# Combine weights in two parts, and another start of the first expert tile, in an attention and mixture-of-experts layer

## The diff under test

There are three parts. (1) The combine weights of the first eleven tiles (`SEEN = T - 5`) are worked out ahead: GpSimd subtracts their highest logits between two steps of the last norms, ScalarE takes the exponentials, VectorE does four operations behind `last_x()`, and ScalarE's DMA queue stores the result behind the tokens; the weights of the last five tiles go the old way, in smaller operations, and the gather waits for both stores. (2) The turned rows of the first expert tile are copied to `xT[0]` by ScalarE and no longer by VectorE. (3) TensorE works out the address of the first tile's expert weights ahead of that tile's turn, and does six unused matmuls and no longer ten before its first product.

```diff
@@ sync @@
-            sp.wait_ge(s["comb_ok"], 4)
-            sp.dma_start(xd.rearrange("(t p) d -> p t d", p=P)[:, :, D:XD], r_comb[:, :, :]).then_inc(s["comb_in"], 16)
+            sp.wait_ge(s["comb_ok"], 3)
+            sp.dma_start(xd_comb[:, SEEN:T, :], r_comb[:, SEEN:T, :]).then_inc(s["comb_in"], 16)
@@ gpsimd @@
+            def shifts(some, found):
+
+                pool.wait_ge(s["rt"], found)
+                first = r_m8[:, some, 0:1].to_broadcast([P, some.stop - some.start, E])
+                pool.tensor_tensor(r_tmp[:, some, :], logit[:, some, :], first, ALU.subtract).then_inc(s["shifts_ok"], 1)
...
             remainder(T - 3)
+            shifts(slice(0, SEEN), RT_SEEN)
             norms(T - 1, 1)
             remainder(T - 2)
             remainder(T - 1)
...
+            shifts(slice(SEEN, T), RT_TOP)
+            pool.wait_ge(s["rt_exp"], 2)
             pool.wait_ge(s["rt"], RT_CUM)
...
-            pool.wait_ge(s["comb_in"], 16)
+            pool.wait_ge(s["comb_in"], 32)
             pool.wait_ge(s["rt"], RT_SLOT)
@@ scalar @@
+            def exponentials_of(some, n):
+
+                act.wait_ge(s["shifts_ok"], n)
+                act.activation(r_ex[:, some, :], r_tmp[:, some, :], ACT.Exp).then_inc(s["rt_exp"], 1)
...
             token_out(T - 3)
+            exponentials_of(slice(0, SEEN), 1)
             logits_kept(T - 2)
...
             token_out(T - 1)
-            act.wait_ge(s["shifts_ok"], 1)
-            act.activation(r_ex[:, :, :], r_tmp[:, :, :], ACT.Exp).then_inc(s["rt_exp"], 1)
+            act.wait_ge(s["rt"], RT_COMB)
+            act.dma_start(xd_comb[:, 0:SEEN, :], r_comb[:, 0:SEEN, :]).then_inc(s["comb_in"], 16)
+            exponentials_of(slice(SEEN, T), 2)
...
             for u in range(2):
                 split_weights(u)
+
+            act.wait_ge(s["xT_ps"], 1)
+            act.activation(xT[0].rearrange("p a c -> p (a c)"), ps_x16[:, 0:512], ACT.Copy).then_inc(s["xT_ok"], 1)
@@ tensor @@
                 if q == -2:
                     registers_for(0)
+                    first_place.append(block_byte(before_of[0], E))
...
                     if q == -1:
-                        spin(10)
+                        spin(6)
                     if live(1):
-                        up_first = block_byte(up, E)
+                        up_first = first_place[0] if q == -1 else block_byte(up, E)
                         pe.wait_ge(s["xT_ok"], q + 2)
@@ vector @@
             last_x()
+            dve.wait_ge(s["rt_exp"], 1)
+            link(v.tensor_reduce(r_sum[:, early], r_ex[:, early, :], AX_X, ALU.add))
+            link(v.reciprocal(r_rs[:, early], r_sum[:, early]))
+            link(v.scalar_tensor_tensor(out=r_p[:, early, :], in0=r_ex[:, early, :], scalar=gate2[:, 0:1],
+                                        in1=r_m16[:, early, :], op0=ALU.mult, op1=ALU.mult))
+            link(v.tensor_tensor(r_comb[:, early, :], r_p[:, early, :], inverse(early), ALU.mult))
+            assert done[0] == RT_COMB
             top_two(late)
...
-            dve.wait_ge(s["rt_exp"], 1)
-            link(v.tensor_reduce(r_sum[:, :], r_ex[:, :, :], AX_X, ALU.add))
-            link(v.reciprocal(r_rs[:, :], r_sum[:, :]))
+            dve.wait_ge(s["rt_exp"], 2)
+            link(v.tensor_reduce(r_sum[:, late], r_ex[:, late, :], AX_X, ALU.add))
+            link(v.reciprocal(r_rs[:, late], r_sum[:, late]))
...
             def moe(q, k, live):
                 n, m = k % 2, (k + 1) % 2
-                if live(2) and q + 1 < FULL:
+                if live(2) and 0 < q + 2 and q + 1 < FULL:
                     tokens_in_place(q, n)
```

More of the change, by code:

```diff
@@ L58, in flamingo_layer @@
     LATE = T - 4
+    SEEN = T - 5
     UNITS = 4 * E
@@ L75, in flamingo_layer @@
     xd_v = xd.rearrange("(t p) d -> t p d", p=P)
+    xd_comb = xd.rearrange("(t p) d -> p t d", p=P)[:, :, D:XD]
     out_rows = out.rearrange("b s d -> (b s) d")
@@ L322, in norm_call, with inverse @@
             return u // 2 if u < LATE else u - LATE // 2
+        def inverse(some):
+            return r_rs[:, some].rearrange("p (t o) -> p t o", o=1).to_broadcast([P, some.stop - some.start, E])
         def tile_count(eng):
@@ L448, in _ @@
                 sp.wait_ge(s[f"xd_out{n}"], 16 * ((T - n + 2) // 3))
-            sp.wait_ge(s["comb_in"], 16)
+            sp.wait_ge(s["comb_in"], 32)
             sp.wait_ge(s["out_in"], 16 * T)
@@ L573, in _ @@
             remainder(T - 1)
[L575 to L578, removed]
+            shifts(slice(SEEN, T), RT_TOP)
+            pool.wait_ge(s["rt_exp"], 2)
             pool.wait_ge(s["rt"], RT_CUM)
-            pool.tensor_scalar(r_p[:, :, :], r_ex[:, :, :], gate2[:, 0:1], None, ALU.mult).then_inc(s["comb_ok"], 1)
+            late = slice(SEEN, T)
+            pool.tensor_scalar(r_p[:, late, :], r_ex[:, late, :], gate2[:, 0:1], None, ALU.mult).then_inc(s["comb_ok"], 1)
             pool.wait_ge(s["comb_ok"], 1)
-            pool.tensor_tensor(r_p[:, :, :], r_p[:, :, :], r_m16[:, :, :], ALU.mult).then_inc(s["comb_ok"], 1)
+            pool.tensor_tensor(r_p[:, late, :], r_p[:, late, :], r_m16[:, late, :], ALU.mult).then_inc(s["comb_ok"], 1)
             pool.wait_ge(s["rt"], RT_INVERSE)
             pool.wait_ge(s["comb_ok"], 2)
-            pool.tensor_tensor(r_comb[:, :, :], r_p[:, :, :],
-                               r_rs[:, :].rearrange("p (t o) -> p t o", o=1).to_broadcast([P, T, E]), ALU.mult)\
-                .then_inc(s["comb_ok"], 2)
+            pool.tensor_tensor(r_comb[:, late, :], r_p[:, late, :], inverse(late), ALU.mult).then_inc(s["comb_ok"], 1)
             pool.wait_ge(s["o_ps"], T)
@@ L1150, in b2_of @@
                     .bitcast(F16)
+            first_place = []
             def register(t):
@@ L1389, in last_x @@
                     .then_inc(s["x2_last"], 1)
-            early, late = slice(0, T - 5), slice(T - 5, T)
+            early, late = slice(0, SEEN), slice(SEEN, T)
             top_two(early)
+            assert done[0] == RT_SEEN
             residual(T - 1)
@@ L1572, in _ @@
             expert_steps(moe, 2, 1)
-RT_TOP, RT_CUM, RT_INVERSE, RT_FIRST, RT_HOT, RT_ROWS, RT_ORDER = 6, 9, 11, 18, 23, 28, 34
-RT_SLOT, RT_LIST, RT_PREV, RT_PLACES = 38, 41, 45, 46
+RT_SEEN, RT_COMB = 2, 8
+RT_TOP, RT_CUM, RT_INVERSE, RT_FIRST, RT_HOT, RT_ROWS, RT_ORDER = 10, 13, 15, 22, 27, 32, 38
+RT_SLOT, RT_LIST, RT_PREV, RT_PLACES = 42, 45, 49, 50
 TURN_AT = 2
```

## The computation

```python
gate_logits = einsum('bsh,eh->bse', layernorm(x), gate_w)
gate_probs = softmax(gate_logits)
top_v, top_i = top_k(gate_probs, 2)
comb_w = einsum('bsk,bske->bse', top_v, one_hot(top_i))
for e in range(8):
    h = silu(einsum('bsh,hf->bsf', x, w1[e]) + b1[e])
    y = einsum('bsf,fh->bsh', h, w2[e]) + b2[e]
    out = out + y * comb_w[..., e:e+1]
x = x + tanh(g_ffn) * out
```

## The kernel as it stood

| what | value |
|---|---|
| median of three runs | 355.63 us (355.14 to 356.22) |
| the profiled execution: its time | 353.75 us |
| its span in the trace | 352.0 us |
| TensorE matmuls busy | 323.4 us (92%) |
| VectorE busy | 268.2 us (76%) |
| GpSimd busy | 209.0 us (59%) |
| ScalarE busy | 173.6 us (49%) |
| chain that ended last | PE 65%, DVE 17%, DMA 8%, issue 4% |
| mean granted TensorE clock | 0.978 |

### Profiler output for the unedited kernel

How to read it: one execution, slowest core, us unless ns; L and a number is a source line. 1 busy time by engine, 2 the same in 40 slices (tenths; PEclk the granted TensorE clock), 3 DMA queues, 4 the chain that set the end, 5 groups by cost and what they waited for, 6 DMA issues and landing times.

```text
span 352.0 us, 11437 instructions
## 1 busy us (share of the span) xinstructions
PE 323.4 (92%) x3490; PEld 266.7 (76%) x3490; DVE 268.2 (76%) x626; ACT 173.6 (49%) x488; POOL 209.0 (59%) x226
## 2 busy tenths in 40 slices
PE   7798899999898899999999999999999999999930
PEld 7467788888797887888888888888888887778710
DVE  4769999999978877878787788877887785665620
ACT  2452355555466357565656555565656633343400
POOL 3486889996763260747557566576574774662330
PEclk9999999999999899999999999999999999999985
DMA  7799999998999420233223323243232423241220
GB/s 245 237 347 422 401 421 401 416 401 327 354 382 386 133 69 19 34 62 47 48 34 62 62 32 63 35 63 48 47 47 48 63 37 57 40 67 23 32 21 12
DMA packets 31406, 53.23 MB, mean 151 GB/s; under 512 B 4834, under 2 KB 25554, under 8 KB 29300
## 3 DMA queue, kind: packets, MB, share of 16 engines
q0 software_dynamic: 9408, 26.63, 29.7%
q1 hardware_dynamic: 18036, 22.51, 18.0%
q10 hardware_dynamic: 3904, 3.33, 2.8%
HBM read 42.29 MB, written 10.17 MB: 149 GB/s over the span
## 4 chain that ended last, share of the span: by engine, by line
PE 65%; DVE 17%; DMA 8%; issue 4%; POOL 2%; ACT 1%; ACTq 0%; SPq 0%; POOLq 0%; DVEq 0%
PE ps L1115 29%; PE ps L1129 16%; PE ps L1132 8%; DVE ps L1295 5%; DMA tokens_split<-xn 3%; DVE sel L1291 3%; PE ps L1143 2%; PE ps L1137 2%; DVE w_parts L1291 2%; DMA sel<-near_rows,win_near 2%; DMA w_parts<-in_L_xattn_Wkv 2%; DVE xs L1327 1%; PE ps L1131 1%; PE ps L1136 1%; PE ps L951 1%
## 5 line engine op out<-in xcount | busy, mean ns | idle before, releaser
L1115 PE MATMUL ps<-sel,w_parts 128*128 128x128 f16 x1776 | 141.4, 219 | 0.9 <-issue 0.9
L1115 PEld LDWEIGHTS ps<-sel,w_parts 128*128 x1776 | 119.3, 98 | 26.0 <-issue 1.6
L843 ACT ACTIVATE sel<-ps,b1T 128x128 f32<-128x128 f32 x296 | 84.3, 368 | 92.1 <-PE ps L1115 91.9
L618 POOL DMA_INDIRECT out<-sel x37 | 63.1, 1705 | 84.5 <-DVE sel L1569 71.3
L1129 PE MATMUL ps<-w_parts,sel 128*128 x259 | 96.3, 379 | 0.2
L1132 PE MATMUL ps<-w_parts,sel 128*128 x259 | 70.6, 273 | 0.0
L610 POOL DMA_INDIRECT sel<-tokens_split,sel x37 | 45.8, 1237 | 15.9 <-DMA tokens_split<-xn 9.3
L1524 DVE SCALAR_TENSOR_TENSOR sel<-sel 128x512 f16<-128x512 f32 x74 | 51.3, 693 | 2.5
L1510 DVE SCALAR_TENSOR_TENSOR w_parts<-w_parts (+1 forms) x32 | 39.0, 1220 | 8.4 <-issue 6.9
L1522 DVE TENSOR_SCALAR sel<-sel 128x512 f16<-128x512 f32 x74 | 33.7, 455 | 8.6 <-ACT sel L843 8.1
L605 POOL TENSOR_TENSOR sel<-sel 128x1 f32<-128x1 f32 x37 | 39.2, 1058 | 1.6 <-PE ps L1143 1.6
(11 more groups left out here) (225 smaller groups left out, 462.1 us busy)
## 6 DMA issues: line engine op xcount, KB each, us to landing
w_parts<-in_L_ffn_w SPq DMA_DIRECT2D x16, 1024.0 KB, 13.5
out<-xs SPq DMA_DIRECT2D x16, 128.0 KB, 9.9
tokens_split<-xsplit ACTq DMA_DIRECT2D x13, 128.0 KB, 6.0
xs<-in_x ACTq DMA_DIRECT2D x2, 512.0 KB, 7.5
xs<-in_x SPq DMA_DIRECT2D x2, 512.0 KB, 5.8
near_rows<-w_parts SPq DMA_DIRECT2D x4, 256.0 KB, 9.6
sel<-tokens_split,sel POOLq DMA_INDIRECT x37, 3.6
out<-sel POOLq DMA_INDIRECT x37
```

The lines of the kernel that those rows point to most:

```text
L618: pool.indirect_dma_start(out_rows, bass.IndirectOffsetOnAxis(slot_row[:, at(q - 1)], 0), y_sb[(k + 3) % 4], None, compute_op=ALU.add).the ...
L843: act.activation(h32[n][:, c * P:c * P + P], ps_h[n][:, c * P:c * P + P], ACT.Silu, bias=biases[:, c:c + 1], scale=1.0 / (X_SCALE * W_SCALE))\
L1115: mm = pe.matmul(ps_h[n][:, c * P:c * P + P], w, xx, start=(i == 0), stop=(i == len(products) - 1))
```

## Expected

The store of the combine weights, then the first gather, then TensorE were taken to bound the kernel. 0.27 + 0.29 + about 0.1, some 0.7 us of 355.63, gave 354.95 us, 8 times in 10 between 354.0 and 356.1.

## On the chip

Run time stayed within half a per cent, down by 0.42%.

The changed kernel takes 354.07 us (353.07 to 354.17, six runs) where the kernel before takes 355.31 us (354.72 to 356.22, six runs): the ratio is 0.9958, with a 95% interval from 0.9941 to 0.9975. The medians differ by 1.24 us, 0.35%; the ratio, which takes all runs, makes it 0.42%, some 1.5 us.

A forecast was written before the change was run, and what follows sets the result against it.

The forecast's parts named there:

- the store and the first gather behind it: Between attention and experts: combine-weight store, 9.31 us, landing about 120.1, then first gather, 0.73 us to issue, 2.93 to land.
- TensorE sets the time from there: From the first gather to the end, TensorE was said to bound the time, so only an earlier first expert product counts.
- the cap: Before the first turn: 72 unused matmuls end at 123.63, turn at 123.90, so an earlier gather brings only about 0.27 us.
- the case without the cap: If the 72 matmuls ended earlier: up to 1.0 + 0.3 + 0.1 = 1.4 us gained, 354.2 us.
- the shorter spin: Before the first expert product: six unused matmuls for ten save 4 of 10 parts of 0.72 us, 0.29 us.
- the split of the store: Combine-weight store: splitting moves bytes to a second queue, not out of the expert weights' way; full 1.0 us not counted on.
- The 1.0 us that a store out of the way was said to be worth at most: At the first gather: the list's last step, also waited for, ends at 119.13, limiting the gain to about 1.0 us.
- VectorE's four new operations cost nothing: Routing: four small operations for the first eleven tiles fall into VectorE's 1.93 us idle before the last logits, costing nothing.
- The smaller operations behind it: Routing on VectorE, behind the last logits: smaller operations may give back 0.1 us.
- The way to the other side: Early store's small packets delay the last expert weights a microsecond or more; over 1.1 us lost, about 356.8; slower, chance 0.10.
- the likeliest case: Whole kernel: time within 0.3% of the kernel before, chance 0.57.

## Looking back

### Why the prediction was right or wrong

The main cause of the measured 1.24 us: the store of the eleven early tiles' weights goes out early, on ScalarE's DMA queue, beside the expert weights that fill SyncE's queue, so that on that queue only the last five tiles' packets are left behind those weights. With this part alone the kernel took 354.12 us, ratio 0.9971 (0.9946 to 0.9996) to the kernel before. With the same weights worked out ahead but stored in one transfer it took 354.85 us beside that, 1.0008 (0.9983 to 1.0033), and with both transfers on SyncE's queue 354.79 us, 1.0000 (0.9984 to 1.0017). Counted from the start of VectorE's last `MAX8`, the store lands after 13.0 to 13.1 us in all three profiled kernels with the early store on ScalarE's queue, and after 13.8 to 14.0 us in all five without.

Point by point:

- That the store and the first gather behind it bound the start of the experts was right: the 0.79 us by which the store lands earlier are found again in the first turn, TensorE's turning of the first gathered tile. That TensorE sets the time from there was right in the main: from the first turn's start to the end of the span it took 228.1 to 228.6 us in seven of the eight profiled kernels. In the eighth, that with the early store alone, it took 229.2 us, as the copy of the first turned rows came late; and where the first products ran at half the clock, most of that loss was made up before the end.
- **The step that failed** is the cap: an earlier gather was to bring about 0.27 us and then wait for 72 unused matmuls on TensorE, which fill its wait and ended 0.28 us ahead of the first turn in the one trace that was read. Those matmuls had taken 5.81 us there, at a granted clock of 0.51 from 118 to 121 us, the 1.2 GHz level. In the trace after the change they took 4.18 us at a granted clock of 1.00, ended at 121.57, and TensorE then stood idle for 1.32 us until the gather came: the earlier gather brought 0.79 us and not 0.27. With the early store alone they also took 4.18 us, and TensorE waited 1.44 us. Halving them showed no gain: 36 of them in the changed kernel give the same ratio, 0.9958, and in the kernel before they cost time, 1.0021 (1.0004 to 1.0039). What is not shown is that the cap never holds: with both stores on SyncE's queue the matmuls took 5.81 us again and ended 17.16 us behind the start of `MAX8`, where the first turn of the changed kernel started after 16.85; and with half of them the granted clock fell to 0.61 over the first products of the changed kernel, which could hide a gain. The prediction had priced the case without the cap, at 354.2 us, and not taken it for the likeliest; the 354.07 come close to it, but in part by luck, as the 0.3 us of the shorter spin that it counts was not found and part of the gain is unexplained. The idle time behind a row is what one execution had, not a bound; this one hung on the clock.
- That the split of the store doesn't take its bytes out of the way of the expert weights was wrong in the same direction. At 114 us of the span 2,104 small packets were still to go before the change and 1,204 after. The Trainium skill, page "DMA: Bandwidth & Descriptors", section "Queues, rings and completion order", says that each DMA engine takes turns between the queues that have work for it, a packet at a time. The trace agrees in so far as both queues moved side by side: after the change ScalarE's queue moved 1,438 packets from 106 to 114 us, before 571, while the rate of all was 381 GB/s against 386. The same page of the Trainium skill, section "Issuing engines are not separate DMA queues", says that issuing from several engines only saves the time of issuing; here that time was large, as SyncE was held for 5.06 us by the issue of one load of expert weights. The same two transfers on one queue gave nothing, and there the early one was issued 3.35 us later (109.98 against 106.63 us); so the runs don't part the place in the line from the time of issue.
- The 1.0 us that a store out of the way was said to be worth at most was nearly reached: 0.79 us at the first turn. The store still comes last: it lands 0.34 us behind the list's last step.
- The 0.29 us for four unused matmuls fewer, ahead of the first product, were not found. With the start of the first tile changed alone (ScalarE's copy, the address ahead, six matmuls for ten) the kernel took 354.86 us, 1.0003 (0.9979 to 1.0027). In the traces the end of the first turn to the second turn, with 18 products between, takes 2.30 us before, 2.37 with this part alone and 2.62 after the whole change. ScalarE's copy of the turned rows takes 0.60 us where VectorE's took 0.42, and the time of the products goes with how long that copy had been done when the last unused matmul ended: before, it had been done for 0.66 us, and the 18 products took 1.18 us in the chain of waits; with this part alone 0.24 us and 1.49; after the whole change 0.05 us and 1.65. That TensorE's stream prepares the products' addresses during the unused matmuls, and has no such time when it waits for the copy, is a reading that was argued and not tried. This part was tried alone only with the late gather. With the early one it may be worth something: the changed kernel with 36 unused matmuls took 353.32 us, and the early store alone, run beside it, 354.12; but those two differ in both, and no run parts them.
- That VectorE's four new operations cost nothing was right: the idle time before the last `MAX8` fell from 1.93 to 0.47 us. The smaller operations behind it gave 0.2 us of the list's time (12.65 against 12.87 us), where 0.1 was said; with all weights in one store this brought nothing (1.0008), since the store comes last.
- The way to the other side, expert weights delayed by the early store, held nothing. ScalarE begins to split them 1.24 us behind the list's step that it waits for (117.76 to 119.00), before 0.82 us (118.20 to 119.02); counted from `MAX8` that is 12.96 us against 12.76, about what it was with both stores on SyncE's queue (12.95). And the first two units are split at 122.92, ahead of the first turn's end at 123.29.

So the sum was 0.7 us and the measured gain 1.24, with 354.95 us predicted against 354.07 measured, at the lower end of the stated range; the likeliest case, no more than 0.3%, was missed. The traces account for 0.79 us at the first turn, less what the first products take back, 0.58 us at the end of the span, which is below the lower end of the measured interval (0.25%, 0.9 us). What makes up the rest is open; the single traces of these kernels scatter by more than it. One candidate is in the traces, and the prediction has no term for it: GpSimd's issue of the first gather took 1.10 us in six of the eight, and 2.08 and 1.88 us in the two in which it began 0.12 and 0.32 us after VectorE had started to split the first expert weights. Before the change it began 0.08 us ahead of that operation, after it 0.66; an execution of the kernel before that falls behind it would lose most of a microsecond. How often that happens no run shows.

### What to carry to other kernels

Here a small store that the next stage waits for stood in the queue behind a large load, and it paid to send out what was known early on another engine's queue, so that only the last rest took its place in line. Working the data out earlier gave nothing until the transfer itself got ahead. And a cap on a gain that is read as a short idle time in one trace should be asked what it hangs on, here on a granted clock that differed from trace to trace.

### What the runs showed of the hardware

Small packets cost little beside large ones of another queue. From 106 to 114 us ScalarE's queue moved 867 packets more after the change than before (1,438 against 571), and SyncE's queue moved 2.53 MB against 2.56. The rate of all queues in that stretch was 377 to 381 GB/s in the three kernels with the early store on ScalarE's queue, and 386 to 390 in the five without: about 3% less, or 0.2 us of the 8 as an estimate.

GpSimd's issue of a gather and VectorE's splitting of weights did not run freely side by side: begun 0.12 and 0.32 us after the first of two such operations of VectorE, the issue of the first gather took 2.08 and 1.88 us; begun ahead of them or at most 0.03 us behind, it took 1.10 us. This is read from the times of eight traces; no run tried it.

The granted clock fell to the 1.2 GHz level also behind idle time that the unused matmuls are there to fill: after 3.88 us without work on TensorE the first 18 products ran at 0.50. After 1.32 us of idle time in the changed kernel they ran at 1.00. But it also fell during 72 unused matmuls without a pause: from 118 to 121 us to 0.51 in the kernel before, and to 0.51 and 0.52 in those with the start of the first tile alone and with both stores on SyncE's queue. It stayed at 1.00 in the changed kernel, whose TensorE had nearly the same work ahead of them; no run settles what made the difference.
